# Two expert numbers packed in one word for TensorE's register loads

## The chip, the cores and the metric

One core of a Trainium2 chip. The metric is the device time of one execution, in microseconds. Lower is better.

## The reference

x holds 128 batches of 128 tokens with 128 features, 16384 tokens. Four blocks follow each other, each added to x: graph attention, a mixture of 16 experts of which each token takes two, a graph convolution, and a layer with binary weights. The change is in the second block, which computes

```python
logits = jnp.einsum('bsd,de->bse', x, gate_w) + gate_b
probs = jax.nn.softmax(logits, axis=-1)
top_probs, top_idx = jax.lax.top_k(probs, 2)
top_probs = top_probs / jnp.sum(top_probs, axis=-1, keepdims=True)
...
hidden = jax.nn.silu(h1) * h2        # h1 = x w1[e], h2 = x w2[e], 256 wide
expert_out = jnp.einsum('bseh,eho->bseo', hidden, w3)
return jnp.einsum('bseo,bse->bso', expert_out, dispatch)
```

## The kernel before, in words

The kernel goes through its stages one behind the other, with a barrier of all engines between them. In the attention stage each token's row is scattered to the region of its first expert in a DRAM tensor (xe_d). The table stage (343 to 366 us) then counts the ranges and writes, for each of 144 tiles of 128 rows and for both choices, the number of the tile's expert (tile_expert, an int32 row on one partition) and the tile's first row (tile_row). tile_expert holds EX0 = 10 zeros, the 288 numbers, and 24 zeros (lines 838, 839, 857).

The expert stage (366 to 857 us) has 144 steps of TE = 2 tiles: steps 0 to 71 for the tokens' first expert, 72 to 143 for the second. Every engine runs through the steps in a loop of eight (`steps`, ring=8) written out in Python, with each task at its own lag behind the newest step:

- SP loads two tiles (xg, L1154) per step, at rows that it reads from tile_row, eight words per four steps. In the first half it also loads x1 (L1168), stores the signs table (L1179) and the result y (L1196), and waits for stores that landed (L1184, L1200).
- POOL scatters the tokens to the regions of their second experts in the first half (L928), and the results in the second half (L944).
- PE, in each step and in this order: `fetch`; `down` for the step five back (L1018, eight matmuls and four address computations, as `w3_s` is read at the expert's number); `tr_second` (L985) in the second half; `tr_hid` (L1007); `tr_first` (L977) in the first half; `up` for the step two back (L996 to L998, six matmuls).
- ACT and DVE split the transposed tile in a high and a low part (L1042, L1077), make silu (L1049) and the product (L1085), copy the transposed product (L1092), and write y (L1056 in the first half, L1118 in the second). ACT's renorm (L1034) scales the tiles of the second half.

Of the kernel before, what the change touches and what calls it, by code (L numbers as in the profile page):

```python
# [8 lines left out]
I32 = mybir.dt.int32  # L9
U32 = mybir.dt.uint32  # L10
ALU = mybir.AluOpType
# [10 lines left out]
E0 = 16  # L22
HID = 256
TP = TOKENS // P + E0
REGION = TOKENS + 2 * P
DL = 5
EX0 = 10
ROWS = (E0 + 1) * REGION
RX = P + 4
E1 = 8  # L30
# [6 lines left out]
TE = 2  # L37
# [33 lines left out]
def group(q, r, ring=4):  # L71
    return ring * q + r
# [46 lines left out]
def alone(eng, ticks):  # L119

    eng.sem_inc(ticks, 1)  # L121

def load_values(nc, row, engine, limit):

    return nc.values_load_multi_w_load_instructions(  # L126
        row, engines=[engine], min_val=0, max_val=limit - 1,
        skip_runtime_bounds_check_because="a count of ranges that ended under a minimum, a row of a region, or a sum of gate bits")[1]

def load_indices(nc, row, limit):

    return load_values(nc, row, mybir.EngineType.PE, limit)

def load_rows(nc, row, limit):

    return load_values(nc, row, mybir.EngineType.SP, limit)
# [27 lines left out]
def build(nc, xt, adj, adjT, W, WT, a12, gate_w, w12, w3, w1l, w1n, w2l, w2n, b1, b2, rows, wgt, projT, out):  # L166
# [4 lines left out]
    def sb(name, shape, dt=F32):  # L171
        name = f"{name}_{len(taken)}" if name in taken else name
        taken.add(name)
        return scope[-1].enter_context(nc.sbuf_tensor(name, shape, dt))
# [21 lines left out]
    with ctx:  # L196
# [13 lines left out]
        psum = [ctx.enter_context(nc.psum_tensor(f"bank{i}", [P, 512], F32)) for i in range(8)]  # L210
# [147 lines left out]

        scope.append(ExitStack())
        w12_hi, w12_lo, w3_s = sb("w12_hi", [P, E0, 2 * HID], F32R), sb("w12_lo", [P, E0, 2 * HID], F32R), sb("w3_s", [P, E0, HID // P, P])  # L360
        tile_expert, tile_row, pad_row = sb("tile_expert", [1, EX0 + 2 * TP + 24], I32), sb("tile_row", [1, 2 * TP + 8], I32), sb("pad_row", [1, 2, E0], I32)
        top = sb("top", [P, BATCH, 2])
        closer = sb("closer", [P, E0])
        w12_s = w12_lo[:, :, :].bitcast(F32)
# [31 lines left out]
        def at8(q, r):  # L396
            return group(q, r, 8)
# [393 lines left out]
        counted, need_i, need, ends = sb("counted", [P, 2, E0]), sb("need_i", [P, 2, E0], I32), sb("need", [P, 2, E0]), sb("ends", [P, 2, E0])  # L791
        gap, weigh = sb("gap", [2 * E0, 1]), sb("weigh", [2 * E0, 2, 2], F16)
        endcol, inside = sb("endcol", [2 * E0, 2]), sb("inside", [2 * E0, TP], F16)
        first_tile = sb("first_tile", [1, 2, TP])
        final = psum[2][:, (G - 1) * OW:G * OW].rearrange("p (k e) -> p k e", k=2)
        with nc.Block() as block:
            @block.gpsimd
            def _(pool):
                pool.memset(pads[:, :, :], 0.0).then_inc(r_pad, 1)
                pool.wait_ge(r_pad, 1)  # L800
                pool.tensor_copy(pads[:, :, P].bitcast(I32), pad_id[:, :]).then_inc(r_pad, 1)

            @block.sync
            def _(sp):
                sp.wait_ge(r_v, 2)
                where = [w for e in range(0, E0, 8) for w in load_rows(nc, pad_row[0:1, 0, e:e + 8], (E0 + 1) * REGION - P)]
                sp.wait_ge(r_pad, 2)
                alone(sp, ticks["sync"])
                for e in range(E0):
                    sp.dma_start(xe_d[bass.ds(where[e], P), :], pads[:, e, :]).then_inc(m_pad, 16)  # L810
                for half in range(2):
                    at = half * (REGION // P - E0)
                    sp.dma_start(spare[:, at:at + E0, :], pads[:, E0:, :]).then_inc(m_pad, 16)
                sp.wait_ge(m_pad, 16 * (E0 + 2))

            @block.scalar
            def _(act):
                act.wait_ge(r_v, 1)
                nc.scalar.activation(weighed[:, :], weighed[:, :], ACT.Exp).then_inc(r_exp, 1)

            @block.vector
            def _(dve):
                v = nc.vector
                link = Links(dve, r_v)
                link.then(v.tensor_tensor(weighed[:, :], top[:, :, 1], top[:, :, 0], ALU.subtract))
                v.tensor_copy(pad_row[0:1, 0, :], final[0:1, 0, :])
                link.then(v.tensor_scalar(pad_row[0:1, 1, :], final[0:1, 1, :], -1.0, float(-P), ALU.mult, ALU.add))
                link.then(v.tensor_tensor(counted[:, :, :], final, first_rank_b[:, :, :], ALU.subtract))
                link.then(v.tensor_scalar(need_i[:, :, :], counted[:, :, :], float(P - 1), None, ALU.add))
                link.then(v.tensor_scalar(need_i[:, :, :], need_i[:, :, :], P.bit_length() - 1, None, ALU.arith_shift_right))  # L830
                link.then(v.tensor_copy(need[:, :, :], need_i[:, :, :]))
                v.tensor_scalar(closer[:, :], need[:, 0, :], float(P), float(-REGION), ALU.mult, ALU.add)
                for k in range(2):
                    last = v.tensor_tensor_scan(ends[:, k, :], need[:, k, :], need[:, k, :], 0.0, ALU.add, ALU.max)
                link.then(last)
                v.tensor_scalar(first_tile[:, 0, :], count[0:1, 0:TP], float(P), None, ALU.mult)
                v.tensor_scalar(first_tile[:, 1, :], count[0:1, 0:TP], float(-P), float(REGION - P), ALU.mult, ALU.add)
                v.memset(tile_expert[:, 0:EX0], 0)
                v.memset(tile_expert[:, EX0 + 2 * TP:], 0)
                link.then(v.memset(tile_row[:, 2 * TP:], 0))  # L840
                dve.wait_ge(r_mm, 1)
                for c in range(2):
                    last = v.tensor_copy(endcol[:, c:c + 1], psum[0][0:2 * E0, c * P:c * P + 1])
                link.then(last)
                v.tensor_scalar(inside[:, :], count[0:2 * E0, 0:TP], endcol[:, 0:1], None, ALU.is_ge)
                v.tensor_copy(weigh[:, 0, :], side_f[:, :])
                link.then(v.tensor_scalar(gap[:, :], endcol[:, 1:2], side_f[:, 1:2], float(REGION // P), ALU.mult, ALU.add))
                link.then(v.scalar_tensor_tensor(gap[:, :], endcol[:, 1:2], -1.0, gap[:, :], ALU.mult, ALU.add))
                link.then(v.scalar_tensor_tensor(gap[:, :], endcol[:, 1:2], side_f[:, 1:2], gap[:, :], ALU.mult, ALU.add))
                link.then(v.tensor_scalar(weigh[:, 1, :], side_f[:, :], gap[:, 0:1], None, ALU.mult))  # L850
                dve.wait_ge(r_exp, 1)
                link.then(v.tensor_scalar(share[:, :], weighed[:, :], 1.0, None, ALU.add))
                link.then(v.reciprocal(share[:, :], share[:, :]))
                link.then(v.tensor_tensor(tail[:, :, 1], weighed[:, :], share[:, :], ALU.mult))
                dve.wait_ge(r_mm, 2)
                for k in range(2):
                    v.tensor_scalar(tile_expert[:, EX0 + k * TP:EX0 + (k + 1) * TP], psum[1 + 2 * k][0:1, 0:TP], float(E0 - 1), None, ALU.min)
                    last = v.scalar_tensor_tensor(tile_row[:, k * TP:(k + 1) * TP], psum[1 + 2 * k][0:1, 256:256 + TP], float(P),
                                                  first_tile[:, k, :], ALU.mult, ALU.add)
                link.then(last)  # L860

            @block.tensor
            def _(pe):
                mm = nc.tensor.matmul
                pe.wait_ge(r_v, 7)
                nc.tensor.transpose(psum[0][0:2 * E0, 0:P], ends[:, :, :].rearrange("p k e -> p (k e)"), ident[:, :])
                nc.tensor.transpose(psum[0][0:2 * E0, P:2 * P], need[:, :, :].rearrange("p k e -> p (k e)"), ident[:, :]).then_inc(r_mm, 1)
                pe.wait_ge(r_v, 13)
                for k in range(2):
                    mm(psum[1 + 2 * k][0:1, 0:TP], weigh[:, 0, k:k + 1], inside[:, :], start=True, stop=True)  # L870
                    last = mm(psum[1 + 2 * k][0:1, 256:256 + TP], weigh[:, 1, k:k + 1], inside[:, :], start=True, stop=True)
                last.then_inc(r_mm, 1)
# [41 lines left out]
        with nc.Block() as block:  # L914
# [40 lines left out]
            def _(pe):  # L955
# [3 lines left out]
                held = {}  # L959
                BACK = 5  # L960

                def fetch(q, r):

                    if r % 4 == 0:
                        first, n = (-BACK, BACK + 2) if r == 0 else (2, 4)
                        got = load_indices(nc, tile_expert[0:1, bass.ds(EX0 + (at8(q, 0) + first) * TE, n * TE)], E0)
                        held.update({first + k: got[k * TE:(k + 1) * TE] for k in range(n)})

                def experts_of(r, lag):
                    return held[(r + lag) % 8 - lag]  # L970
# [867 lines left out]
```

## Time and profile before

| what | us |
|---|---|
| median of three runs | 1470.24 (1468.47 to 1474.09) |
| the profiled execution's own time | 1466.15 |
| its span, first to last instruction | 1464.4 |
| PE busy | 1059.9 (72%) |
| DVE busy | 909.1 (62%) |
| POOL busy | 886.9 (61%) |
| ACT busy | 814.1 (56%) |

Times in the rows below are counted from the span's start. PEld is PE's weight load, PEldq and SPq are sequencer instructions, which don't count as busy. In the timeline each row is a start, a length, and a group of instructions; in brackets stands the idle time ahead of it with what ended it. "issue" means that the engine waited for nothing that the profile shows.

### The profile page before, as it was taken

Reading aid. Unit: us, or ns where it says so; the run is one execution under the profiler, and the core shown is the slowest. Engines: PE = TensorE matmul, PEld = TensorE weight load, DVE = VectorE, ACT = ScalarE, POOL = GpSimd, SP = SyncE. Lnnn points to the kernel's source line nnn. Section 1 sums busy time; section 2 is a strip of 40 time slices with the busy share of each in tenths; the row PEclk is TensorE's granted clock in tenths of the full one; section 3 lists DMA queues with packets and bytes.
Section 4 is the critical chain, followed back from the end, with each engine's and each line's share of the span. In section 5 each row is a group of like instructions: output and inputs, shape, how many; then the busy total and the mean of one; then the engine's idle time right before and its main releaser. Section 6 shows DMA issues by size and latency. Waiting matters only on the chain. (4 is left out here: it accounts for less than half of the span.)

```text
span 1464.4 us, 33993 instructions
## 1 busy us (share of the span) xinstructions
PE 1059.9 (72%) x7597; PEld 894.3 (61%) x7598; DVE 909.1 (62%) x4088; ACT 814.1 (56%) x2068; POOL 886.9 (61%) x962
## 2 busy tenths in 40 slices
PE   0787888860888988999999919999999933544100
PEld 0566777750677877888888816777777733543100
DVE  3689889972586666677777737789898730012222
ACT  0798898940444545655555516888788713543100
POOL 1378677772666666146666667767776570057776
PEclk9999999965899999999999959999999855555555
DMA  4323334523566666555555234544342105779643
GB/s 181 125 71 111 130 129 137 166 71 102 165 188 196 197 185 186 171 184 172 176 178 177 75 128 136 154 128 133 116 127 76 45 30 101 148 156 224 157 128 119
DMA packets 232340, 204.32 MB, mean 140 GB/s; under 512 B 93348, under 2 KB 174248, under 8 KB 231976
## 3 DMA queue, kind: packets, MB, share of 16 engines
q1 hardware_dynamic: 173576, 144.45, 34.1%
q0 software_dynamic: 25088, 44.09, 10.0%
q10 hardware_dynamic: 33568, 14.68, 4.3%
q14 instruction: 82, 0.67, 0.2%
q8 instruction: 26, 0.43, 0.1%
HBM read 89.74 MB, written 104.99 MB: 133 GB/s over the span
## 5 line engine op out<-in xcount | busy, mean ns | idle before, releaser
L944 POOL DMA_INDIRECT y_d<-yo,y_row x144 | 137.9, 957 | 123.2 <-DVE y_row L1111 98.1
L1697 POOL DMA_INDIRECT ye<-yb_d,slot x128 | 126.3, 987 | 125.3 <-DMA yb_d<-yb_s 86.9
L1018 PEld LDWEIGHTS bank<-w_s,hidT 128*128 128x128 f32 x1152 | 147.9, 191 | 52.6 <-issue 44.1
L1018 PE MATMUL bank<-w_s,hidT 128*128 x1152 | 156.1, 279 | 27.9 <-issue 22.7
L928 POOL DMA_INDIRECT xe_d<-x1s,ix x128 | 130.6, 1020 | 57.2 <-issue 29.8
L1314 POOL DMA_INDIRECT sorted_d<-sx,slot x128 | 125.4, 980 | 58.6 <-issue 34.2
L1762 DVE TENSOR_TENSOR oe<-ye,rows_b 128x512 f32<-128x512 bf16 x32 | 22.5, 702 | 219.5 <-DMA ye<-yb_d,slot 219.5
L480 POOL DMA_INDIRECT xe_d<-xn,ix x128 | 130.6, 1020 | 37.3 <-issue 35.0
L1049 ACT ACTIVATE gate<-bank 128x256 f32<-128x256 f32 x288 | 94.8, 381 | 104.6 <-PE bank L998 75.7
L1307 POOL DMA_INDIRECT yg<-y_d,slot x128 | 125.2, 978 | 45.6 <-issue 36.0
L1092 DVE COPY hidT<-bank 128x512 f32<-128x512 f32 x144 | 99.5, 691 | 82.2 <-PE bank L1007 76.5
L1716 PE MATMUL bank<-signs,xsT 128*64 x512 | 73.6, 309 | 100.3 <-DMA xsT<-sorted_d 68.1
L1042 ACT ACTIVATE xT_hi<-bank 128x256 fp32r<-128x256 f32 x144 | 55.4, 385 | 136.7 <-PE bank L977 94.2
L1716 PEld LDWEIGHTS bank<-signs,xsT 128*64 128x64 bf16 x512 | 64.0, 127 | 109.8 <-issue 106.0
L1735 ACT ACTIVATE yb_s<-bank 64x512 bf16<-64x512 f32 x128 | 68.6, 584 | 107.9 <-PE bank L1716 101.6
L996 PE MATMUL bank<-w_lo,xT_hi 128*128 x288 | 127.1, 441 | 0.0
L998 PE MATMUL bank<-w_hi,xT_hi 128*128 x288 | 114.2, 397 | 0.0
L997 PE MATMUL bank<-w_hi,xT_lo 128*128 x288 | 113.4, 394 | 0.0
L1085 DVE TENSOR_TENSOR hid<-gate,bank 128x256 f32<-128x256 f32 x288 | 106.9, 412 | 2.4 <-ACT gate L1049 2.4
L1007 PE MATMUL bank<-ident,hid 128*128 128x128 f32 x576 | 86.9, 274 | 0.0
L1118 DVE SCALAR_TENSOR_TENSOR yo<-bank,xg 128x128 f32<-128x128 f32 x144 | 43.9, 347 | 50.3 <-PE bank L1018 50.3
L1077 DVE TENSOR_TENSOR xT_lo<-bank,xT_hi 128x256 fp32r<-128x256 f32 x144 | 60.0, 417 | 23.2 <-ACT xT_hi L1042 22.9
(258 smaller groups left out, 2969.5 us busy)
## 6 DMA issues: line engine op xcount, KB each, us to landing
xg<-xe_d SPq DMA_DIRECT2D x288, 66.0 KB
y_d<-yo SPq DMA_DIRECT2D x72, 128.0 KB
sorted_d<-zeros SPq DMA_DIRECT2D x32, 288.0 KB
xa<-in_xt_dram SPq DMA_DIRECT2D x32, 256.0 KB
xd<-in_xt_dram SPq DMA_DIRECT2D x32, 256.0 KB
x_d<-xo SPq DMA_DIRECT2D x32, 256.0 KB, 3.3
x1s<-x_d SPq DMA_DIRECT2D x32, 256.0 KB, 3.3
sgn_d<-sg SPq DMA_DIRECT2D x32, 256.0 KB
```

The costliest lines, as they stand in the source:

```text
L480: pool.indirect_dma_start(xe_d, bass.IndirectOffsetOnAxis(ap=ix1[:, r, j:j + 1], axis=0), xn2[:, r, j, :], None).then_inc(a_sc[r], 16)
L928: pool.indirect_dma_start(xe_d, bass.IndirectOffsetOnAxis(ap=ix2[:, r, j:j + 1], axis=0), x1s[:, r, j, :], None).then_inc(x1_sc[r], 16)
L944: pool.indirect_dma_start(y2_d, bass.IndirectOffsetOnAxis(ap=y_row[:, r, k:k + 1], axis=0), yo[:, r, k, :], None).then_inc(y2_sc[r], 16)
L996: mm(bh[r % 2][k][:, :], xT_hi[:, r % 4, k, :], w_lo, start=True, stop=False)
L997: mm(bh[r % 2][k][:, :], xT_lo[:, r % 4, k, :], w_hi, start=False, stop=False)
L998: last = mm(bh[r % 2][k][:, :], xT_hi[:, r % 4, k, :], w_hi, start=False, stop=True)
L1018: last = mm(by[:, k * P:(k + 1) * P], hidT[:, r % 4, k, c * P:(c + 1) * P], w3_s[:, bass.ds(experts[k], 1), c, :].rearrange("p a c -> p (a ...
L1085: last = v.tensor_tensor(hid[:, r % 4, k, :], gate[:, r % 2, k, :], bh[r % 2][k][:, HID:2 * HID], ALU.mult)
L1307: pool.indirect_dma_start(yg[:, t % 8, j, :], None, y_d, bass.IndirectOffsetOnAxis(ap=slot[:, 0, t * G + j:t * G + j + 1], axis=0)).then_i ...
L1314: pool.indirect_dma_start(sorted_d, bass.IndirectOffsetOnAxis(ap=slot1[:, t * G + j:t * G + j + 1], axis=0), sx[:, t % 8, j, :].bitcast(BF ...
L1697: pool.indirect_dma_start(ye[:, t % 8, j, :], None, yb_d, bass.IndirectOffsetOnAxis(ap=slot1[:, t * G + j:t * G + j + 1], axis=0)).then_in ...
L1716: last = mm(psum[r % 2 * BANKS + h][0:PB, k * P:(k + 1) * P], xsT[:, r, b * PB:(b + 1) * PB], signs[:, bass.ds(pats[b], 1), :].rearrange(" ...
```

## The change

The two expert numbers of a step (its two tiles) are packed in one word, first + 16 x second. The table stage writes the numbers to a float row (one_expert) and packs them with one more operation of DVE. tile_expert is half as long: 5 zeros, 144 words, 12 zeros. PE reads 7 words at r = 0 and 4 at r = 4, and takes the two numbers out of a word by AND with 15 and by a shift of four bits. `with_bounds` states a range for the program's builder.

```diff
--- before.py
+++ after.py
@@ -24,7 +24,7 @@
 TP = TOKENS // P + E0
 REGION = TOKENS + 2 * P
 DL = 5
-EX0 = 10
+EX0 = 5
 ROWS = (E0 + 1) * REGION
 RX = P + 4
 E1 = 8
@@ -358,7 +358,7 @@
 
         scope.append(ExitStack())
         w12_hi, w12_lo, w3_s = sb("w12_hi", [P, E0, 2 * HID], F32R), sb("w12_lo", [P, E0, 2 * HID], F32R), sb("w3_s", [P, E0, HID // P, P])
-        tile_expert, tile_row, pad_row = sb("tile_expert", [1, EX0 + 2 * TP + 24], I32), sb("tile_row", [1, 2 * TP + 8], I32), sb("pad_row", [1, 2, E0], I32)
+        tile_expert, tile_row, pad_row = sb("tile_expert", [1, EX0 + TP + 12], I32), sb("tile_row", [1, 2 * TP + 8], I32), sb("pad_row", [1, 2, E0], I32)
         top = sb("top", [P, BATCH, 2])
         closer = sb("closer", [P, E0])
         w12_s = w12_lo[:, :, :].bitcast(F32)
@@ -791,7 +791,7 @@
         counted, need_i, need, ends = sb("counted", [P, 2, E0]), sb("need_i", [P, 2, E0], I32), sb("need", [P, 2, E0]), sb("ends", [P, 2, E0])
         gap, weigh = sb("gap", [2 * E0, 1]), sb("weigh", [2 * E0, 2, 2], F16)
         endcol, inside = sb("endcol", [2 * E0, 2]), sb("inside", [2 * E0, TP], F16)
-        first_tile = sb("first_tile", [1, 2, TP])
+        first_tile, one_expert = sb("first_tile", [1, 2, TP]), sb("one_expert", [1, 2 * TP])
         final = psum[2][:, (G - 1) * OW:G * OW].rearrange("p (k e) -> p k e", k=2)
         with nc.Block() as block:
             @block.gpsimd
@@ -836,7 +836,7 @@
                 v.tensor_scalar(first_tile[:, 0, :], count[0:1, 0:TP], float(P), None, ALU.mult)
                 v.tensor_scalar(first_tile[:, 1, :], count[0:1, 0:TP], float(-P), float(REGION - P), ALU.mult, ALU.add)
                 v.memset(tile_expert[:, 0:EX0], 0)
-                v.memset(tile_expert[:, EX0 + 2 * TP:], 0)
+                v.memset(tile_expert[:, EX0 + TP:], 0)
                 link.then(v.memset(tile_row[:, 2 * TP:], 0))
                 dve.wait_ge(r_mm, 1)
                 for c in range(2):
@@ -854,10 +854,12 @@
                 link.then(v.tensor_tensor(tail[:, :, 1], weighed[:, :], share[:, :], ALU.mult))
                 dve.wait_ge(r_mm, 2)
                 for k in range(2):
-                    v.tensor_scalar(tile_expert[:, EX0 + k * TP:EX0 + (k + 1) * TP], psum[1 + 2 * k][0:1, 0:TP], float(E0 - 1), None, ALU.min)
+                    v.tensor_scalar(one_expert[:, k * TP:(k + 1) * TP], psum[1 + 2 * k][0:1, 0:TP], float(E0 - 1), None, ALU.min)
                     last = v.scalar_tensor_tensor(tile_row[:, k * TP:(k + 1) * TP], psum[1 + 2 * k][0:1, 256:256 + TP], float(P),
                                                   first_tile[:, k, :], ALU.mult, ALU.add)
                 link.then(last)
+                twos = one_expert[:, :].rearrange("o (t k) -> o t k", k=TE)
+                link.then(v.scalar_tensor_tensor(tile_expert[:, EX0:EX0 + TP], twos[:, :, 1], float(E0), twos[:, :, 0], ALU.mult, ALU.add))
 
             @block.tensor
             def _(pe):
@@ -963,8 +965,8 @@
 
                     if r % 4 == 0:
                         first, n = (-BACK, BACK + 2) if r == 0 else (2, 4)
-                        got = load_indices(nc, tile_expert[0:1, bass.ds(EX0 + (at8(q, 0) + first) * TE, n * TE)], E0)
-                        held.update({first + k: got[k * TE:(k + 1) * TE] for k in range(n)})
+                        got = load_indices(nc, tile_expert[0:1, bass.ds(EX0 + at8(q, 0) + first, n)], E0 * E0)
+                        held.update({first + k: (got[k] & (E0 - 1), (got[k] >> 4).with_bounds(min_val=0, max_val=E0 - 1)) for k in range(n)})
 
                 def experts_of(r, lag):
                     return held[(r + lag) % 8 - lag]
```

## Rows read from the trace of the kernel before

**Rows 1.** The page, parts 1 and 2: busy us, then tenths in 40 slices.

```profile
PE 1059.9 (72%) x7597; PEld 894.3 (61%) x7598; DVE 909.1 (62%) x4088; ACT 814.1 (56%) x2068; POOL 886.9 (61%) x962
...
PE   0787888860888988999999919999999933544100
```

**Rows 2.** Windows: us, then busy us and count of each engine, clock, DMA share, GB/s.

```profile
366.00:585.00 219.00, 191.61 (x1206) 163.55 (x1206) 143.84 (x304) 106.35 (x271) 146.07 (x189) 0.96 0.66 187
585.00:848.00 263.00, 251.08 (x1676) 222.10 (x1675) 193.07 (x552) 149.47 (x410) 138.97 (x147) 1.00 0.51 159
```

**Rows 3.** Waits of PE, 366 to 585 us, then 585 to 848: total us, times, longest.

```profile
PE bank L1018 <- issue: 12.7, 11, 2.4
...
PE bank L1018 <- issue: 10.0, 20, 1.3
```

**Rows 4.** Tile tile_expert: ns min/median/max, then first and last start.

```profile
L126 PEldq TENSOR_LOAD <-tile_expert x37: 1336/1943/3265, 366.8 to 834.7; - x37
```

**Rows 5.** Line L126 alone around 723 and 736 us, same columns.

```profile
L126 PEldq TENSOR_LOAD <-tile_expert x1: 2309/2309/2309, 722.9 to 722.9; - x1
...
L126 PEldq TENSOR_LOAD <-tile_expert x1: 1426/1426/1426, 736.0 to 736.0; - x1
```

**Rows 6.** Timeline of PE, 721 to 738 us: start, us.

```profile
721.79 1.05 PE L1018 MATMUL bank<-w_s,hidT 128*128 x8
...
724.48 0.39 PE L998 MATMUL bank<-w_hi,xT_hi 128*128 x1
725.45 1.15 PE L1018 MATMUL bank<-w_s,hidT 128*128 x8 [0.58 <-issue]
...
728.48 1.05 PE L1018 MATMUL bank<-w_s,hidT 128*128 x8
...
731.42 1.05 PE L1018 MATMUL bank<-w_s,hidT 128*128 x8
...
734.36 1.05 PE L1018 MATMUL bank<-w_s,hidT 128*128 x8
...
737.76 1.15 PE L1018 MATMUL bank<-w_s,hidT 128*128 x8 [0.30 <-issue]
```

**Rows 7.** Waits of SP's queue, 400 to 585 us, then 585 to 848.

```profile
SPq L1184 <- DMA sgn_d<-sg: 20.1, 21, 1.7
...
SPq L121 <- DVE yo L1118: 66.9, 61, 2.3
```

**Rows 8.** Timeline of SP, 528 to 544 us, and of PE at 535.98.

```profile
532.68 0.90 SPq L1154 DMA_DIRECT2D xg<-xe_d  x2
...
539.33 0.90 SPq L1154 DMA_DIRECT2D xg<-xe_d  x2
...
535.98 0.44 PE L977 MATMUL bank<-ident,xg 128*128 128x128 f32 x2 [0.46 <-DMA xg<-xe_d]
```

**Rows 9.** Other register loads: tiles block_pat, tile_row and pad_row.

```profile
L126 PEldq TENSOR_LOAD <-block_pat x32: 1102/1244/1829, 1218.3 to 1358.7; - x32
...
L126 SPq TENSOR_LOAD <-tile_row x36: 521/533/952, 367.2 to 817.1; - x36
...
L126 SPq TENSOR_LOAD <-pad_row x18: 271/528/987, 343.5 to 450.9; - x18
```

**Rows 10.** Timeline, 621 to 627 us: renorm behind a late load.

```profile
625.47 0.88 ACT L1034 ACTIVATE xr<-xg 128x128 f32<-128x128 f32 x2 [1.58 <-DMA xg<-xe_d]
```

**Rows 11.** Line L1018, 727.9 to 728.6 us, and L997, 660 to 840.

```profile
L1018 PEldq FUSED_REGOPS  x4: 46/46/46, 728.0 to 728.4; - x4
...
L997 PEldq ALU_OP  x117: 32/32/36, 660.2 to 839.8; - x117
```

**Rows 12.** Timeline, 350 to 366 us: the end of the table stage.

```profile
351.87 0.28 DVE L858 SCALAR_TENSOR_TENSOR tile_row<-bank,first_tile 1x144 int32<-1x144 f32 x1
355.24 2.12 SPq L813 DMA_DIRECT2D xe_d<-pads  x2
```

**Rows 13.** Timeline of POOL, 846 to 860 us: the next stage's first gather.

```profile
858.64 0.98 POOL L1307 DMA_INDIRECT yg<-y_d,slot  x1 [6.87 <-ACTq L1472]
```

## The prediction

> **What bounds the kernel now.** I read the page first: PE is the busiest engine at 72%, and in the expert stage (slices 11 to 24 of 40) its digits stand at 8 and 9 [rows 1]. The windows split that stage in two: 366 to 585 us (steps 0 to 63) has PE busy 191.6 of 219 us, 585 to 848 us has 251.1 of 263, at a granted clock of 0.96 and 1.00 [rows 2]. The table of waits says what the rest is: PE waits for "issue" in front of L1018, 12.7 us in the first part and 10.0 us in the second [rows 3]. "Issue" means that PE's sequencer was late. What it does there is the load of expert numbers: 37 TENSOR_LOADs with a median of 1943 ns [rows 4]. They alternate, and the reader should take in which is which: the first (366.8) is step 0's and the last (834.7) step 144's, so the odd ones are those of r = 0. The load at r = 4 fetches 8 words and takes 2309 ns, the one at r = 0 fetches 14 words and takes 1426 ns [rows 5].
>
> The timeline prices both. An undisturbed step is 731.42 - 728.48 = 2.94 us from down to down. With the 8-word load it is 725.45 - 721.79 = 3.66, with the 14-word load 737.76 - 734.36 = 3.40, and the step behind is 728.48 - 725.45 = 3.03, as the weights were not loaded ahead [rows 6]. So a round of eight steps loses 0.72 + 0.46 + 2 x 0.09 = 1.36 us.
>
> Why is a 2.3 us load not hidden? At 722.9 it starts 1.6 us ahead of the last matmul of its step (724.48) [rows 5, 6] and ends 0.7 us behind that matmul's start: the sequencer is that far ahead and no further. In the Trainium skill, "TensorE: Matmul & The Clock Gate" (its table of specs), TensorE's queue is 64 deep. A step has 20 matmuls and 20 weight loads, so by the depth alone the load would be hidden and the change worth nothing (1470). The trace disagrees with that reading, since 0.97 us lie between the starts of the matmuls on both sides of the load, and I give it no chance of its own.
>
> The first part is another matter. SP there waits for nothing but its own signs store (20.1 us) [rows 7]; the rest of the time it issues, one step after another. Its xg loads go out at 532.68 and, two steps on, at 539.33, every 3.3 us, while PE needs 2.94; and PE's L977 at 535.98 has waited for the one issued at 532.68 [rows 8]. SP paces steps 13 to 63, and a PE that stalls less there waits longer for xg. In the second part SP waits 66.9 us for DVE's yo, so it follows PE [rows 7].
>
> **The change, part by part.**
> 1. *Half the words.* r = 4: 8 to 4 words; r = 0: 14 to 7. Their duration is the unknown. Words are not all of it: on PE 16 words of block_pat take from 1102 ns, 14 words 1426, 8 words 2309; on SP eight words 533 and a single word from 271 [rows 5, 9]. What the 8-word load has against it may be its start, 14 words past a multiple of 16; PE's other loads start on one. After the change it starts at word 7 of 8, no better. Bounds for the new loads: below, SP's 271 ns; above, as long as now. I take half of each, 1.15 and 0.70 us: both rows that differ in words alone (SP, one against eight) differ by half, and the bytes are halved.
> 2. *What may be hidden.* r = 4: the stall of 0.72 us is gone if the load is 0.72 shorter (1.58 us or less). r = 0: 0.46 shorter, 0.95 or less. To win back the late weights too it takes 0.2 us more on each. With 1.15 and 0.70 all of it goes; at 1.0 for r = 0 the last 0.1 would stay.
> 3. *How many.* The 8-word loads of steps 68 to 140 are ten, the 14-word ones of steps 72 to 136 nine. 10 x 0.81 + 9 x 0.55 = 13.1 us. Steps 64 to 84 have longer loads than the regular ones (the longest of all is 3265 ns) [rows 4], and step 64's is partly in front of a late xg: I add 1.0. Off again: about 0.1 for each r = 0 load, 0.9; and 1.0 for steps 72 to 78, where renorm's xr waits 1.58 us for xg once [rows 10] and an earlier PE meets data that is not there.
> 4. *Register arithmetic.* AND for the first number, shift for the second, at each use: four per step, two in up, two in down. They should go into the address instructions that stand there anyway. Three operations cost 46 ns, one 32 [rows 11], so some 7 ns more each. Two of them lie between the last wait and the load, one behind it: under 0.03 us a load, 0.4 in all. If each is an instruction of its own the price is another (below).
> 5. *Steps 0 to 63*: nothing, as SP covers it. Were SP's cover gone, 12.7 us would be the most [rows 3].
> 6. *Table stage.* DVE writes the numbers to a float row and adds one 1x144 operation (0.28 us by L858, and about 0.15 for its link). DVE is done at 352.15, while SP's last two pad stores are issued until 357.4 and PE's first load comes at 366.8 [rows 12, 4]: hidden; without that cover 0.45. The memset of 12 words in place of 24 and the smaller tile: nothing.
> 7. *Behind the stage* nothing hides the gain: PE's last matmul is at 848 [rows 2] and the next stage's first gather at 858.64, with POOL's last scatters and the barrier between them; POOL has been idle for 6.87 us by then [rows 13].
>
> Sum: 13.1 + 1.0 - 0.9 - 1.0 - 0.4 = 11.8, say 12 us. The profiled execution took 1466.15 us (span 1464.4), 4 below the median of the three runs, 1470.24; a saving in fixed stalls carries over, so 1454 for such an execution and 1458.2 for the median.
>
> What is late next? In the second part POOL: two scatters a step of about 0.98 us, by the gather of the same kind [rows 13], and 0.3 between. PE at 2.94 stays the slower, so it doesn't bind.
>
> **The rivals.**
> *A. The length is not in the words.* A load costs what it costs, by its start or by what else uses the path. For it: 14 words are faster than 8, and 16 faster than 14 [rows 5, 9]. Against it: SP's one word from 271 ns, eight from 521 [rows 9]. Then the stalls stay, gain 0 to 4 us: 1466 to 1470. In between, r = 0 keeps its length and only r = 4 shrinks: 10 x 0.81 = 8 us, 1462, which still counts as faster.
> *B. The arithmetic is the new bound (slower).* The AND and shift are done at the fetch, each as an instruction. Sequencer instructions follow each other every 0.13 us (four between 728.0 and 728.4) [rows 11]. 14 of them at r = 0 are 1.8 us behind a load of 0.70: 2.5 against 1.43 now, 1.1 worse x 9 = 9.9; at r = 4 eight are 1.0, and 1.15 + 1.0 is 0.15 better than now, x 10 = 1.5. In all 8 us slower, 1478. It decides once more than about five instructions stand behind the r = 0 load. Against it: the address products of today are formed at each use, four per step at L1018, not at the fetch [rows 11].
> *C. Used at each place but not fused.* Four more instructions a step, about 0.5 us of sequencer time, of which two and then one are beside the load: 0.35 us of lead lost. r = 4 is hidden still, r = 0 keeps about a third of its stall: gain 10 us, 1460.
> *D. PE isn't the end of the second part*: xg or POOL takes over a step of 2.94. For it, only the small margin of rows 10. Gain 5 us, 1465.
>
> **How the numbers follow.** Forecast with C: 0.58. A in full 0.22, D and the weak halves 0.11, B 0.09. About 0.5% (7 us) is what a measurement of this kernel can tell from no change. Faster by more than that (under 1462.9): 0.6, which is the forecast, C and a little of A's middle; within it 0.32; slower 0.08, nearly all B. The range leaves out B and the best end, in which everything is hidden and steps 64 to 80 give two more: 1453.5 to 1470.5.
>
> **What would show it.** Step 1: TENSOR_LOAD of tile_expert about 1.15 and 0.70 us in turn. Steps 2 and 3: "issue" ahead of L1018 after 585 us from 10.0 to under 2 us; down to down 2.94 also across the loads; PE's last matmul near 836. Step 4: still four address instructions a step at L1018, 46 to 55 ns. Step 5: xg issued every 3.3 us in the first part, and PE's wait for xg grown by what "issue" lost. Wrong if the loads are as long as before (A), if a row of ALU instructions stands behind them (B), or if the first part, too, gets shorter.

## The result and the profile after

| | before | after |
|---|---|---|
| median, us | 1469.63 (8 runs) | 1460.38 (8 runs) |
| lowest to highest | 1466.14 to 1474.09 | 1458.3 to 1462.78 |
| ratio to before | | 0.9943, 95% interval 0.9929 to 0.9957 |
| span of the profiled execution | 1464.4 | 1457.7 |

The change makes the kernel 0.57% faster, 8.4 us by the ratio and 9.3 by the medians. The forecast was 12 us.

The page's parts 1 and 2 of the changed kernel, then its windows (the stage ends 9 us earlier, so the last one ends at 839), against [rows 1, 2]:

```profile
PE 1066.6 (73%) x7597; PEld 898.1 (62%) x7598; DVE 909.2 (62%) x4089; ACT 814.2 (56%) x2068; POOL 890.1 (61%) x962
...
PE   0788888860789998999999929999999934544100
```

```profile
366.00:585.00 219.00, 194.68 (x1205) 161.59 (x1205) 143.50 (x304) 106.43 (x271) 148.03 (x189) 0.97 0.66 187
585.00:839.00 254.00, 249.69 (x1676) 222.75 (x1676) 193.43 (x553) 149.49 (x410) 139.05 (x145) 1.00 0.53 165
```

PE is busy for 249.7 of 254 us in the second part, where it was 251.1 of 263: the same work in 9 us less. The first part still takes until 585.

The waits of PE, 366 to 585 us and then 585 to 839, against [rows 3], with the waits for xg and hidT that stood there before as well (26.8 and 3.3 us in the first part). Lines have moved by two: L1020 is the old L1018, L979 the old L977.

```profile
PE bank L979 <- DMA xg<-xe_d: 31.0, 17, 20.4
PE bank L1020 <- issue: 5.0, 10, 1.0
PE bank L1020 <- DVE hidT L1094: 2.8, 4, 1.0
...
PE bank L1020 <- DVE hidT L1094: 1.9, 2, 1.0
PE bank L1020 <- issue: 1.4, 4, 0.8
```

In the second part the wait for issue fell from 10.0 to 1.4 us. In the first it fell from 12.7 to 5.0, a gain of 7.7, but the wait for xg grew from 26.8 to 31.0 us and PE's busy time by 3.1 (191.6 to 194.7); the time did not move.

The register loads: all of them, then that of r = 0 near 730 and that of r = 4 near 742, against [rows 4, 5], and the timeline's rows of L1020 around them, against [rows 6]. A step is the time from one row of L1020 to the next; 2.94 us is the undisturbed one.

```profile
L126 PEldq TENSOR_LOAD <-tile_expert x37: 1005/1125/2082, 366.7 to 825.6; - x37
...
L126 PEldq TENSOR_LOAD <-tile_expert x1: 1128/1128/1128, 730.3 to 730.3; - x1
...
L126 PEldq TENSOR_LOAD <-tile_expert x1: 1323/1323/1323, 742.1 to 742.1; - x1
```

```profile
719.89 1.05 PE L1020 MATMUL bank<-w_s,hidT 128*128 x8
...
728.71 1.05 PE L1020 MATMUL bank<-w_s,hidT 128*128 x8
...
731.93 1.15 PE L1020 MATMUL bank<-w_s,hidT 128*128 x8
...
734.97 1.05 PE L1020 MATMUL bank<-w_s,hidT 128*128 x8
...
740.86 1.05 PE L1020 MATMUL bank<-w_s,hidT 128*128 x8
...
743.80 1.05 PE L1020 MATMUL bank<-w_s,hidT 128*128 x8
```

The 4-word load (r = 4) takes 1.32 us where the 8-word one took 2.31, and its step lasts 743.80 - 740.86 = 2.94: it is hidden whole. The 7-word load (r = 0) takes 1.13 us, not half of 1.43. Its step lasts 731.93 - 728.71 = 3.22, and the next 3.04. A round of eight is 743.80 - 719.89 = 23.91 us, where 8 x 2.94 would be 23.52. So 0.39 us of the old 1.36 are left, all of it at r = 0.

Last, the arithmetic. These are the sequencer's address instructions at L998 (for `up`) and at L1020 (for `down`), from 730 to 840 us. The kernel before has no ALU_OP in either place; the added one is read here as the AND.

```profile
L998 PEldq FUSED_REGOPS  x68: 46/66/85, 733.1 to 830.8; - x68
L998 PEldq ALU_OP  x34: 32/36/36, 733.0 to 830.4; - x34
...
L1020 PEldq FUSED_REGOPS  x148: 46/46/85, 731.8 to 837.9; - x148
L1020 PEldq ALU_OP  x15: 36/36/36, 731.7 to 832.3; - x15
```

Half of it fused. No instruction was added for the shift, but some address instructions now take 85 ns where they took 46; the AND is an instruction of its own (36 ns). It stands once a step at L998, but only 15 times in 37 steps at L1020 (148 address instructions, four a step), so it is not repeated at each use.

### The profile page after: what moved, and what is told of

The parts are those of the page before. It is cut to its first block and busy times, and to the rows that moved or that the text cites. A ratio compares the mean times of both kernels' runs of the same rounds, so it can differ in the third digit from the quotient of the medians.

```text
span 1457.7 us, 34175 instructions
## 1 busy us (share of the span) xinstructions
PE 1066.6 (73%) x7597; PEld 898.1 (62%) x7598; DVE 909.2 (62%) x4089; ACT 814.2 (56%) x2068; POOL 890.1 (61%) x962
## 5 line engine op out<-in xcount | busy, mean ns | idle before, releaser
L1020 PEld LDWEIGHTS bank<-w_s,hidT 128*128 128x128 f32 x1152 | 147.7, 191 | 34.8 <-issue 24.7
L1020 PE MATMUL bank<-w_s,hidT 128*128 x1152 | 154.5, 277 | 12.0 <-issue 6.5
L1764 DVE TENSOR_TENSOR oe<-ye,rows_b 128x512 f32<-128x512 bf16 x32 | 22.3, 696 | 219.5 <-DMA ye<-yb_d,slot 219.5
L998 PE MATMUL bank<-w_lo,xT_hi 128*128 x288 | 126.7, 440 | 0.0
```

The costliest lines, as they stand in the source:

```text
L998: mm(bh[r % 2][k][:, :], xT_hi[:, r % 4, k, :], w_lo, start=True, stop=False)
L1020: last = mm(by[:, k * P:(k + 1) * P], hidT[:, r % 4, k, c * P:(c + 1) * P], w3_s[:, bass.ds(experts[k], 1), c, :].rearrange("p a c -> p (a ...
```

## The experiments

All ratios are to the kernel before, run on the same chip beside them. Its median was 1468.1 us beside e1 to e4, 1473.4 beside e5 to e8 and 1468.3 beside e9 to e12, so medians from different groups are compared by their ratios. The diffs show only the part of a line that changes; `...` stands for what is left out. Where a round of the second part is given, it is a seventh of the time between the starts of the loads of steps 80 and 136; it is 24.88 us before and 23.90 after.

**1 and 2: the arithmetic alone, and the packed loads without it.**

```diff
--- before, e1
-tensor_scalar(tile_expert[...], psum[...], float(E0 - 1), None, ALU.min)
+tensor_scalar(tile_expert[...], psum[...], float(E0 - 1), float(E0 + 1), ALU.min, ALU.mult)
-held.update({first + k: got[k * TE:(k + 1) * TE] ...})
+held.update({first + k: (got[k * TE] & (E0 - 1), (got[k * TE + 1] >> 4).with_bounds(...)) ...})
--- after, e2
-twos[:, :, 1], float(E0), twos[:, :, 0], ALU.mult, ALU.add
+twos[:, :, 1], 0.0, twos[:, :, 0], ALU.mult, ALU.add
-(got[k] & (E0 - 1), (got[k] >> 4).with_bounds(...))
+(got[k], got[k])
```

> Before, with its 14 and 8 words, but each number is stored as 17 times itself and taken out by AND or shift, so the arithmetic of the change stands beside the old loads. If the arithmetic is free (forecast): loads 1.4 and 2.3 us as before, time within 1 us of before (1469.6). If it eats PE's lead (rival C): the AND is an instruction of its own, 0.1 us each, two of the extra instructions in front of each load and one behind, the idle ahead of L1018 in the second part grows from 10.0 to 13 us or more and the time by 3 to 5 us.

> The changed kernel without AND and shift: 7 and 4 words, and both tiles of a step use the first tile's expert. Its output is not the reference's: second tiles meet a wrong expert's weights. If the arithmetic is free: the same time as the changed kernel (1460.4), down to down behind the 7-word load 3.2 us as there. If the arithmetic costs lead: that step falls to 3.0 or less, and the time by 2 to 3 us to about 1458.

e1: 1471.9 us, ratio 1.0020 (1.0002 to 1.0038). A round takes 25.25 us, 0.37 more than before, and PE's waits from 585 to 848 us are:

```profile
PE bank L1018 <- issue: 14.1, 20, 1.2
```

14.1 us by issue in place of 10.0 [rows 3]. So beside the old loads the arithmetic costs 0.37 us a round and about 3 us in all (0.3 to 5.6 by the interval).

e2: 1456.3 us, ratio 0.9922 (0.9894 to 0.9950), a round 23.72 us, 0.18 less than in the changed kernel. But e2 is not the changed kernel less its arithmetic. Its row for L1020 from 730 to 840 us is:

```profile
L1020 PEldq FUSED_REGOPS  x74: 46/46/46, 731.3 to 836.3; - x74
```

That is half of the 148 address instructions above. As both tiles use one number, half of the addresses are gone too, and e2 can't tell which of the two gave the 0.18 us. Its interval also overlaps the changed kernel's. What the arithmetic costs in the changed kernel is estimated below from other traces, at about 0.1 us a round.

**3, 4 and 9: what sets a load's length.**

```diff
--- after, e3
-bass.ds(EX0 + at8(q, 0) + first, n)
+bass.ds(EX0 + at8(q, 0) + first, 8)
--- before, e4
-EX0 = 10
+EX0 = 12
--- after, e9
-EX0 = 5
+EX0 = 6
```

> The changed kernel with 8 words read at both places instead of 7 and 4 (the extra ones are not used); the starts stay at word 8q and 8q+7. If words set the length: the load at r = 4 goes from 1.32 back to about 2.3 us and its step stalls by 0.7 again (some 7 us slower), the one at r = 0 stays near 1.1. If the start or the surroundings set it: 1.3 us stays.

> Before with 12 zeros ahead of the numbers instead of 10: the same 14 and 8 words, but the 8-word load now starts at a multiple of 16 words and the 14-word one two past it. If the start sets the length: the 8-word load falls from 2.3 to 1.3 us or less, its stall goes, the 14-word load grows somewhat; time 5 to 8 us below before. If words alone set it: both as before, time as before.

> The changed kernel with 6 zeros ahead instead of 5: 4 words from 8q+8 and 7 words from 8q+1. New theory (0.25 us a word from a start that is no multiple of 8 words; from such a start 0.13 to 0.15 a word, and 0.59 for a whole eight): 4 words 0.5 to 0.6 us instead of 1.0 to 1.3, 7 words 1.75 us or more instead of 1.13, so the r = 0 stall grows by 0.6 and the time to about 1466. If the start doesn't matter: 1.3 and 1.1 as in the changed kernel, 1460.

e3: 1463.96 us, ratio 0.9983 (0.9968 to 0.9997). e4: 1510.87 us, 1.0294 (1.0254 to 1.0335). e9: 1466.66 us, 0.9992 (0.9973 to 1.0012). The tile's row in the trace of each (ns min/median/max), and the single loads: of e3 r = 0 and then r = 4, of e4 r = 4 and then r = 0, of e9 r = 0.

```profile
L126 PEldq TENSOR_LOAD <-tile_expert x37: 589/784/2605, 365.2 to 829.9; - x37
...
L126 PEldq TENSOR_LOAD <-tile_expert x1: 644/644/644, 732.5 to 732.5; - x1
...
L126 PEldq TENSOR_LOAD <-tile_expert x1: 2343/2343/2343, 743.9 to 743.9; - x1
```

```profile
L126 PEldq TENSOR_LOAD <-tile_expert x37: 595/3484/4687, 365.4 to 877.5; - x37
...
L126 PEldq TENSOR_LOAD <-tile_expert x1: 982/982/982, 751.7 to 751.7; - x1
...
L126 PEldq TENSOR_LOAD <-tile_expert x1: 3993/3993/3993, 764.0 to 764.0; - x1
```

```profile
L126 PEldq TENSOR_LOAD <-tile_expert x37: 330/1717/2314, 369.4 to 834.2; - x37
...
L126 PEldq TENSOR_LOAD <-tile_expert x1: 1717/1717/1717, 736.2 to 736.2; - x1
```

In e3 the load of r = 0 reads one word more than in the changed kernel and takes 0.64 us instead of 1.13, where I had expected it to stay near 1.1. The one of r = 4 is back at 2.34 with 8 words from 8q+7, as expected. In e4 nothing but the start moved: the 8 words, now on a multiple of 16, take 0.6 to 1.0 us instead of 2.3, and the 14 words, now two past one, 4.0 instead of 1.4. That is not "grows somewhat", as I had written: the kernel loses 43 us. The longer load alone, 2.6 us a round, is not the whole of that: a round goes from 24.88 to 28.82 us although r = 4's stall is gone, and the step behind the long load takes 4.7 or 5.7 us instead of 3.03. Why was not followed. e9 came out as expected in time (1466) and for the 7 words (1.72 us); the 4 words took 0.60 to 0.72 us in most of the second part, but only 0.33 at the shortest, less than the expected 0.5.

The shortest or least disturbed load of each kind:

| words | start in tile_expert, words past a multiple of 8 | kernel | us |
|---|---|---|---|
| 4 | 0 | e9, r = 4 | 0.33 |
| 8 | 0 | e3, r = 0 | 0.59 |
| 16 | 0 | e6, r = 0 | 1.10 |
| 7 | 0 | after, r = 0 | 1.06 to 1.13 |
| 14 | 0 | before, r = 0 | 1.34 |
| 4 | 7 | after, r = 4 | 1.01 |
| 7 | 1 | e9, r = 0 | 1.72 |
| 8 | 6 | before, r = 4 | 1.96 |
| 14 | 2 | e4, r = 0 | 3.48 |

All nine fit one rule, which was put together from them: 0.07 us plus 0.23 to 0.26 us per access, where an access brings four words if the load started at a multiple of 8 and four are left, and one word otherwise. 7 words are 1 + 3 accesses, 14 are 3 + 2, 8 are two, 16 are four; from any of the other starts tried each word is one. "SBUF — State Buffer" in the Trainium skill (section "Door 1: The DMA port swizzle") says that SBUF has lines of 16 bytes, which is four such words; that this is the reason was not tested here. Lines alone don't give these numbers: if the tile starts on a line, 14 words from two past a multiple of 8 lie in four lines, and they took 14 accesses. (The starts are counted from the tile's own start, and no view tells where that lies.) A start at a multiple of 4 that is none of 8 was not tried.

**5 and 6: both loads from a multiple of 8, with and without packing.**

```diff
--- after, e5
-first, n = (-BACK, BACK + 2) if r == 0 else (2, 4)
+first, n = (-BACK, 8) if r == 0 else (3, 8)
--- before, e6
-first, n = (-BACK, BACK + 2) if r == 0 else (2, 4)
+first, n = (-BACK, 8) if r == 0 else (3, 4)
```

> The changed kernel with 8 words at both places, both starting at a multiple of 8 words (8q and 8q+8; r = 4 now takes the words of lags +3 to +10). If a load costs 0.59 us for 8 words from such a start, 0.13 to 0.15 us for each word over, and 0.25 us a word from any other start (new theory): both loads 0.6 us, no idle by issue ahead of L1020 in the second part, the stall behind the 7-word load (0.28 us and 0.1) gone: 3 to 4 us under the changed kernel, 1456 to 1457. If the extra words or the surroundings set it (old view, length by words): both longer than 7 and 4 words, 1461 or more.

> Before, not packed, without the arithmetic: 16 words from 16q and 8 words from 16q+16. New theory: 1.10 and 0.6 us instead of 1.4 and 2.3, so the r = 4 stall is gone and the r = 0 stall falls from 0.46 to about 0.15 us: 10 to 11 us under before, 1458, as good as packing. If packing (fewer words) was the reason for the gain: no more than 2 us under before.

e5: 1459.74 us, ratio 0.9908 (0.9886 to 0.9929). e6: 1463.81 us, 0.9923 (0.9900 to 0.9946). The changed kernel had 0.9943 (0.9929 to 0.9957): e5 is ahead of it by some 5 us by the ratios (3 to 4 were expected), with the intervals just touching, and e6 is not told apart from it. The tile's row of e5, then of e6:

```profile
L126 PEldq TENSOR_LOAD <-tile_expert x37: 589/614/1054, 368.4 to 826.5; - x37
```

```profile
L126 PEldq TENSOR_LOAD <-tile_expert x37: 591/1102/1603, 370.6 to 833.4; - x37
```

e5's round is 23.56 us, against a floor of 8 x 2.94 = 23.52, so nothing of the fetch is left in steps 80 to 136. e6's round is 23.89, that of the changed kernel (23.90), without packing and without arithmetic. One of its r = 0 loads with its step:

```profile
L126 PEldq TENSOR_LOAD <-tile_expert x1: 1180/1180/1180, 738.7 to 738.7; - x1
...
737.04 1.05 PE L1018 MATMUL bank<-w_s,hidT 128*128 x8
740.20 1.15 PE L1018 MATMUL bank<-w_s,hidT 128*128 x8
```

What packing bought could be had by moving the border between the two loads by one step: r = 4's starts one step later, and r = 0's reads one step more.

Two single loads of e5, of r = 0 and then r = 4, both 8 words from a multiple of 8:

```profile
L126 PEldq TENSOR_LOAD <-tile_expert x1: 607/607/607, 732.6 to 732.6; - x1
...
L126 PEldq TENSOR_LOAD <-tile_expert x1: 866/866/866, 744.0 to 744.0; - x1
```

The first begins 1.6 us behind the start of the newest `down`, the second 1.2 us, with PE as busy at both. From step 84 to 136 all of r = 0 take 0.59 to 0.72 us and all of r = 4 0.86 to 0.87. So where in the step a load falls also counts. In e12 below, the r = 4 load begins 3.2 us behind `down` and takes 0.59 us throughout the second part. In e2 the 4 and 7 words are read from 0.8 and 1.1 us behind `down` and take about 1.45 and 1.4 to 1.6 us there, more than in the changed kernel. What they share with the matmuls beside them was not tested.

**7 and 8: SP's pace in the first part.**

```diff
-(13, signs_stored, 0, 2 * NG)
+(14, signs_stored, 0, 2 * NG)
```

> Before, with SP's wait for the landed signs one step later (lag 14 for 13). If SP paces steps 13 to 63 (forecast): about 1 us less per two steps there, until PE's own 3.3 us a step with its loads takes over: 10 to 20 us under before. If something else paces that part: no change within 2 us, and SP waits elsewhere.

> The same with the changed kernel. If SP's pace is what hid the change in steps 0 to 63, the change is worth about as much there as in the second part once SP is quicker: 15 to 20 us under before with that edit, in place of 8 to 9. If not: 8 to 9 again.

e7: 1459.17 us, ratio 0.9904 (0.9877 to 0.9930). e8: 1443.94 us, 0.9794 (0.9769 to 0.9819). The waits of SP's queue in e7, 400 to 570 us:

```profile
SPq L121 <- ACT yo L1056: 5.5, 8, 1.3
SPq L1200 <- DMA y_d<-yo: 0.4, 1, 0.4
```

The 20.1 us of waiting for the landed signs [rows 7] are gone, SP now waits for ACT, and step 64's load comes 208.5 us after step 0's in e7, where it took 219.3 before and 219.5 after. With that, the change is worth 1459.17 - 1443.94 = 15.2 us instead of 9.3, and step 64's load comes at 201.9 us in e8. SP's pace hid the change in steps 0 to 63: of the 15.2 us, 6.6 are there (208.5 against 201.9).

**10, 11 and 12: the repairs together.** e10 is e5's edit and e8's, e11 is e6's and e7's. e12 is e11 with PE's transposes first:

```diff
-[(0, fetch, 0, EG + BACK), (BACK, down), (0, tr_second, HG, EG), (4, tr_hid), (0, tr_first, 0, HG), (2, up)]
+[(0, tr_second, HG, EG), (4, tr_hid), (0, tr_first, 0, HG), (0, fetch, 0, EG + BACK), (BACK, down), (2, up)]
```

> Both repairs on the changed kernel: 8 words at both places from multiples of 8, and SP's wait a step later. Theory: nothing is left of the fetch anywhere and SP doesn't pace, so the e8 kernel's time less its 7-word stalls in both parts (17 x 0.3): 1438 to 1441. If the arithmetic's instructions bind once the loads are short: no better than e8, 1444.

> The same repairs without packing: 16 and 8 words. Theory: the 16-word load (1.10 us) keeps a stall of 0.15 to 0.25 us at r = 0 and no arithmetic is there: 1442 to 1445, within 4 us of the packed one.

> As e11, and in each step PE's transposes (tr_second, tr_hid, tr_first) are issued ahead of fetch and down instead of behind. The six transposes are 0.65 us more of issued work when the load begins, so the 16-word load is hidden too, without packing: 1439 to 1442, at or below the packed one. If the transposes wait for their data (hid, xg, xr) and hold down behind them: slower than e11.

| kernel | median, us | ratio to before (interval) |
|---|---|---|
| e10, packed | 1438.16 | 0.9793 (0.9766 to 0.9820) |
| e11, not packed | 1440.20 | 0.9813 (0.9786 to 0.9840) |
| e12, transposes first | 1512.40 | 1.0297 (1.0268 to 1.0326) |

PE's waits in e10 over the whole stage, 366 to 824 us, and in e12 from 585 to 848:

```profile
PE bank L979 <- DMA xg<-xe_d: 25.9, 10, 20.0
PE bank L1020 <- DVE hidT L1094: 4.7, 6, 0.9
PE bank L1020 <- issue: 0.5, 2, 0.3
```

```profile
PE bank L1007 <- DVE hid L1085: 25.7, 58, 0.5
PE bank L1018 <- issue: 13.2, 16, 1.4
```

e10 has 0.5 us of issue left where the kernel before had 22.7. By its trace it is ahead of e8: the last load of the stage comes 437.0 us after the first, against 442.5. By the ratios neither e8 (0.9794) nor e11 (0.9813) is told apart from it. e12 fails as the second half of its expectation said: in the second part PE now waits for DVE's hid in front of the transposes, 58 times, with down and the next fetch held behind it, and a round goes from e11's 23.87 to 31.12 us. The 25.7 us of that wait are not the whole loss; how the rest builds up along the ring of PE, ACT and DVE was not followed.

## Why the prediction was right, and where it was off

*The bound.* Right. PE's sequencer, held by its register loads, was what PE waited for in the second part; making the loads shorter brought the rounds to within 0.04 us of 8 x 2.94 (e5).

*Part 1, half the words.* This is the term that was mis-sized. I took half the length for both, 1.15 and 0.70 us. Measured: 1.32 (1.01 in the first part) and 1.13. For r = 4 the halving held, as each of its words is an access before and after. For r = 0 it did not: 14 words are five accesses and 7 words four. The reason I gave for half was weak as well: SP's rows go from one word to eight and the time only doubles (0.27 to 0.53 us), which does not say that half the words take half the time. I had seen that the start might matter and that 16 words took less than 14, and wrote that the new start was "no better"; I did not ask what the words over a multiple of four cost, and the r = 0 load now has 3 of them.

*Part 2, what is hidden.* The thresholds held: r = 4 needed 1.58 us or less and is hidden at 1.32; r = 0 needed 0.95 and has 1.13 plus an AND, and keeps 0.28 + 0.10 us. The 0.28 can be split by e6, whose r = 0 load takes 1.18 us without arithmetic and whose step lasts 740.20 - 737.04 = 3.16, a stall of 0.22. At 1.13 us that would be about 0.18 for the length (an estimate); the other 0.10 is the AND, as the next matmul starts 0.46 us behind the load's end in the changed kernel and 0.36 before.

*Part 3, the count.* I had left 0.9 us for the late weights and 0.4 for the arithmetic. With 0.39 us a round left, nine times, it is 3.5 instead of 1.3, so 2.2 go off 11.8, of which about 1.6 are the 7-word load's length and the rest the AND. That gives 9.6; the last load of the stage starts 9.1 us earlier (834.7 and 825.6). The two terms of 1.0 us for steps 64 to 80 cancel in the sum, and neither was seen by itself: those steps became 1.8 us shorter, what two ordinary rounds give. The profiled spans are 6.7 apart and the medians 9.3. What lies behind the last load differs from one profiled execution to the next: 629.6 us before, 632.1 after, and from 629.4 to 634.7 over all fourteen traces.

*Part 4, the arithmetic.* Put at 0.4 us; e1 shows about 3 beside the old loads, and in the changed kernel the estimate is 0.10 us a round, 0.9 in all. I expected both operations to go into the address instructions. Only the shift did. The AND stands 1.4 times a step where I had counted two. Rival C gave 1460, which is what came out, but in part by luck: it had all four operations unfused and a 7-word load of 0.70 us. What r = 0 keeps comes more from the load's length than from the arithmetic. Rival B did not happen: the operations stand at their uses, not at the fetch.

*Part 5, steps 0 to 63.* Right for the time: step 64's load comes 219.5 us after step 0's, as before. With SP freed (e7, e8) the change is worth 15.2 us. What should show it was met in part: of the 7.7 us that issue gave back, the wait for xg took 4.2, and the rest went into a longer busy time of PE, which I had not foreseen.

*Parts 6 and 7.* Right. The packing on DVE ends near 352.3, with PE's first load still at 366.7, and POOL's first gather of the next stage moved with PE, from 858.64 to 849.39.

*Rival A*, that the length is not in the words, had something in it: the start decides whether a word costs 0.25 or 0.06 us. It did not come true because r = 4's new start (8q+7), like its old one, is no multiple of 8, so each word still costs an access, and there half the words did mean about half the time.

## What to carry to other kernels

On PE, a register load's time went by its accesses and not by its words: choose the start and round the count up before you pack the data. Reading more words can be quicker, and it needs no arithmetic. And look which queue paces a stretch before you count a gain there: the same change was worth 9 us or 15, depending on one wait of SP.

## What the runs showed of the hardware

- A TENSOR_LOAD of PE takes, at its shortest, 0.07 us plus 0.23 to 0.26 us per access, four words at a time if it starts at a multiple of 8 words (counted in its tile), else word by word: 8 words took 0.59 or 1.96 us by their start alone.
- The same load is longer at some places of a step: 8 words from a multiple of 8 took 0.87 us when begun 1.2 us behind the start of `down`, 0.59 to 0.72 when begun 1.6 behind (e5, steps 84 to 136), and 0.59 when begun 3.2 behind (e12). What it shares with the matmuls stays open.
- In PE's address arithmetic the shift added no instruction, at 85 ns against 46 for the address instruction, and the AND did: 36 ns, and 0.10 us from its start to the next one's.
